# Reordering VectorE's opening and moving the first inverse root to GpSimd in a one-core macaron block

## The diff under test

Three edits. The helper `rsqrt` goes; for the first input GpSimd computes the inverse root with its addition and its power, in a new function `inverse_deviation` that `layer_norm` calls too; GpSimd waits for the first moments (`mv_ready` 1), and VectorE waits for the root through a new semaphore `root_ready`. And in VectorE's opening stream `moments(0, 1)` stands behind `low_weights(0)`, `low_weights(1)`, `split_xt(0)` and `low_weights(2)`, with `low_weights(1)` now ahead of `split_xt(0)`.

```diff
-        def rsqrt(engine, link):
-
-            link(engine.tensor_scalar(vhalf[:, :], mv[:, :, 1], EPS, None, ALU.add))
-            link(engine.tensor_scalar(rstd[:, :].bitcast(i32), vhalf[:, :].bitcast(i32), -0.5, RSQRT_MAGIC, ALU.mult, ALU.add))
-            link(engine.tensor_scalar(vhalf[:, :], vhalf[:, :], -0.5, None, ALU.mult))
-            for _ in range(3):
-                link(engine.tensor_tensor(newton[:, :], rstd[:, :], vhalf[:, :], ALU.mult))
-                link(engine.tensor_tensor(newton[:, :], newton[:, :], rstd[:, :], ALU.mult))
-                link(engine.scalar_tensor_tensor(rstd[:, :], newton[:, :], 1.5, rstd[:, :], ALU.add, ALU.mult))
...
+            def inverse_deviation():
+
+                link(nc.gpsimd.tensor_scalar(vhalf[:, :], mv[:, :, 1], EPS, None, ALU.add))
+                return nc.gpsimd.tensor_tensor(rstd[:, :], vhalf[:, :], inverse_root[:, :], ALU.pow)
+
             def layer_norm(n, b):
 
                 pool.wait_ge(mv_ready, n + 1)
-                link(nc.gpsimd.tensor_scalar(vhalf[:, :], mv[:, :, 1], EPS, None, ALU.add))
-                link(nc.gpsimd.tensor_tensor(rstd[:, :], vhalf[:, :], inverse_root[:, :], ALU.pow))
+                link(inverse_deviation())
...
             link(nc.gpsimd.memset(inverse_root[:, :], -0.5))
+            pool.wait_ge(mv_ready, 1)
+            inverse_deviation().then_inc(root_ready, 1)
             layer_norm(1, 1)
...
             moments(0, 0)
-            v.wait_ge(mv_ready, 1)
-            rsqrt(nc.vector, link)
+            v.wait_ge(root_ready, 1)
             for t in range(NT):
                 i = nc.vector.tensor_scalar(XN[:, 0, t, :], X[:, t, :], mv[:, t, 0:1], rstd[:, t:t + 1],
                                             ALU.subtract, ALU.mult)
             i.then_inc(xn_ready, 1)
+            low_weights(0)
+            low_weights(1)
+            split_xt(0)
+            low_weights(2)
             moments(0, 1)
-            low_weights(0)
-            split_xt(0)
-            low_weights(1)
-            low_weights(2)
             router_shift(0)
```

More of the change, by code:

```diff
@@ L27, in macaron_block @@
     EPS = 1e-5
-    RSQRT_MAGIC = float(0x5F3759DF)
     SPAN = P * (NT * (NT + 1) // 2)
@@ L52, in macaron_block @@
         stats, mv, rstd = sb("stats", [P, NT, 6]), sb("mv", [P, NT, 2]), sb("rstd", [P, NT])
-        vhalf, newton, inverse_root = sb("vhalf", [P, NT]), sb("newton", [P, NT]), sb("inverse_root", [P, NT])
+        vhalf, inverse_root = sb("vhalf", [P, NT]), sb("inverse_root", [P, NT])
         XN = sb("XN", [P, 2, NT, D])
@@ L95, in macaron_block @@
         va_set = sem("va_set")
-        mv_ready = sem("mv_ready")
+        mv_ready, root_ready = sem("mv_ready"), sem("root_ready")
         xn_ready, xt_ready, xh_ready, xl_ready = sem("xn_ready"), sem("xt_ready"), sem("xh_ready"), sem("xl_ready")
```

## The program it belongs to

```
x = x + 0.5 * moe(layernorm(x))      # 8 experts, top 2, and a gated shared expert
x = x + attention(layernorm(x))      # 16 heads, causal, ALiBi
x = x + 0.5 * moe(layernorm(x))      # the same weights again

layernorm(x) = (x - mean(x)) / sqrt(var(x) + 1e-5)     # over the last 128
moe(x): probs = softmax(x @ router_w); the two largest probs weigh
        silu(x @ w1[e]) @ w2[e]; plus sigmoid(x @ gw) * ((silu(gate) * up) @ down)
```

## Baseline

| | |
|---|---|
| median of 3 runs | 324.27 us (324.04 to 324.76) |
| profiled execution | 322.91 us |
| its span, first to last instruction | 320.8 us |
| TensorE busy | 286.1 us, 89% of the span |
| VectorE busy | 253.4 us, 79% |
| ScalarE busy | 171.5 us, 53% |
| GpSimd busy | 124.4 us, 39% |
| mean granted TensorE clock | 0.973 of full speed |

### Its profile

How to read it: one execution, slowest core, us unless ns; L and a number is a source line. 1 busy time by engine, 2 the same in 40 slices (tenths; PEclk the granted TensorE clock), 3 DMA queues, 4 the chain that set the end, 5 groups by cost and what they waited for, 6 DMA issues and landing times.

```text
span 320.8 us, 7148 instructions
## 1 busy us (share of the span) xinstructions
PE 286.1 (89%) x2328; PEld 185.2 (58%) x2328; DVE 253.4 (79%) x1061; ACT 171.5 (53%) x326; POOL 124.4 (39%) x253
## 2 busy tenths in 40 slices
PE   0398998998995998999899999999999999999994
PEld 0387886996762534334343344233444798889894
DVE  4459899788999688897969989999621698988775
ACT  2233234432422678875878978787888343324330
POOL 0367243605134145547315533484733342420200
PEclk9999999999999579998999999999999999999999
DMA  6820000362031014421104411110000001000011
GB/s 179 217 34 1 2 0 4 121 199 76 1 135 65 1 54 148 144 62 52 40 15 149 150 53 54 53 53 4 4 2 3 0 2 33 2 11 25 1 33 35
DMA packets 20668, 17.73 MB, mean 55 GB/s; under 512 B 2460, under 2 KB 19420, under 8 KB 20572
## 3 DMA queue, kind: packets, MB, share of 16 engines
q1 hardware_dynamic: 19912, 17.05, 17.7%
q10 hardware_dynamic: 720, 0.23, 0.3%
HBM read 9.74 MB, written 7.34 MB: 53 GB/s over the span
## 4 chain that ended last, share of the span: by engine, by line
PE 58%; DVE 19%; issue 7%; POOL 7%; ACT 4%; DMA 2%; SPq 1%; DVEq 0%; POOLq 0%; ACTq 0%
PE bank L841 14%; PE bank L971 10%; PE bank L939 8%; PE bank L779 7%; DVE X L638 6%; PE bank L780 5%; PE bank L781 5%; DVE masked_s L706 4%; POOL probs L373 2%; DVE stats L575 2%; PE bank L912 2%; DMA X<-in_x 2%; PE bank L981 2%; ACT probs L483 2%; PE bank L994 1%
## 5 line engine op out<-in xcount | busy, mean ns | idle before, releaser
L706 DVE CUSTOM_DVE_ANT_0 masked_s<-bank,causal_sb 128x512 f32<-128x512 f32 (+3 forms) x256 | 109.8, 486 | 13.5 <-PE bank L912 13.2
L483 ACT ACTIVATE probs<-bank 128x512 f32<-128x512 f32 x160 | 89.8, 602 | 28.3 <-PE bank L939 27.4
L638 DVE SCALAR_TENSOR_TENSOR X<-bank,coef,X 128x128 f32<-128x128 f32 x288 | 80.7, 343 | 21.1 <-PE bank L841 14.6
L841 PEld LDWEIGHTS bank<-w_sb,act 128*128 128x128 f32 x512 | 67.8, 193 | 5.9
L841 PE MATMUL bank<-w_sb,act 128*128 128x128 f32 x512 | 68.1, 276 | 0.0
L373 POOL TENSOR_SCALAR_AFFINE_SELECT probs<-probs 128x512 f32<-128x512 f32 x64 | 39.8, 635 | 68.5 <-ACT probs L483 68.5
L912 PE MATMUL bank<-KA,QA 54*128 54x512 bf16 (+3 forms) x256 | 59.1, 318 | 6.9 <-DVE smax L706 6.0
L422 ACT ACTIVATE act<-bank 128x512 f32<-128x512 f32 x72 | 41.8, 594 | 40.2 <-PE bank L781 40.2
L939 PE MATMUL bank<-QA,KA 57*128 57x128 bf16 (+3 forms) x256 | 59.2, 317 | 0.2
L971 PE MATMUL bank<-probs,VA 128*32 128x256 f32 (+2 forms) x640 | 52.8, 399 | 1.4 <-issue 0.9
L779 PE MATMUL bank<-XH,w_hi 128*128 128x512 f32 x88 | 42.8, 486 | 4.9 <-DVE gated L623 2.3
(11 more groups left out here) (83 smaller groups left out, 320.2 us busy)
## 6 DMA issues: line engine op xcount, KB each, us to landing
qk_scratch<-qk_parts SPq DMA_DIRECT2D x8, 384.0 KB, 2.6
QA<-qk_scratch SPq DMA_DIRECT2D x32, 96.0 KB, 2.2
KA<-qk_scratch SPq DMA_DIRECT2D x32, 96.0 KB, 2.3
qk_scratch<-qk_parts SPq DMA_DIRECT2D x8, 256.0 KB, 2.9
qk_scratch<-qk_parts SPq DMA_DIRECT2D x8, 128.0 KB, 2.8
QA<-smaxT SPq DMA_DIRECT2D x64, 3.0 KB
out_x<-X SPq DMA_DIRECT2D x4, 256.0 KB, 2.3
X<-in_x SPq DMA_DIRECT2D x3, 256.0 KB, 6.6
```

What stands on the lines that cost most here:

```text
L483: nc.scalar.activation(dst, src, ACT.Exp).then_inc(exp_done, 1)
L638: m = nc.vector.scalar_tensor_tensor(X[:, b * NT + t, :], Y_BANK[i % 3][:, t * P:(t + 1) * P], coef[:, j % 2, t, n:n + 1], X[:, b * NT + t ...
L706: r = nc.vector.tensor_tensor_reduce(masked_s[:, u % 4, off:off + n], bank[:, off:off + n], causal_sb[:, S - n:S], 1.0, -3e38, ALU.add, AL ...
L841: m = nc.tensor.matmul(Y_BANK[i % 3][:, r], a, w2_sb[:, n, :], start=True, stop=True)
```

## On the chip

| | before | after |
|---|---|---|
| median, 22 runs each | 324.25 us | 321.89 us |
| profiled execution | 322.91 us | 318.92 us |
| its span | 320.8 us | 317.2 us |
| its time beside the span | 2.11 us | 1.72 us |
| instructions | 7148 | 7138 |

What follows compares the result with a forecast made beforehand. The opening's waits up to the first accumulation were taken as the bound; the order's 2.7 us, cut to 1.9 by GpSimd's layer norm, with nothing for the root, gave 324.27 - 1.9 = 322.4 us, range 321.3 to 324.2.

Steps and rivals of the forecast that it cites:

- The bound: Opening: the start of the first accumulation (L638) decides; what the opening wins should reach the end whole.
- The order: VectorE's opening: `low` starts 2.7 us earlier; GpSimd's layer norm ahead of `lead` cuts the gain to 1.9 us.
- The root's price on the path: First input's moments' end to XN, root on GpSimd: 1.66 us, so XN starts 0.76 us earlier.
- Worth nothing: The faster root in the opening: 0.8 us of slack before `low`, so 0.8 us slower would not change the time.
- I carry its difference to the median unchanged: Execution time outside the span, 2.1 us, and its 1.36 us distance to the median: taken as unmoved by the change.
- The shared resource: VectorE's two-input work meets GpSimd's layer norm, 13.9 to 17: only `ex` may wait, 1.04 us at most, without delaying `lead`.
- `rest` missing the subtraction: `rest` misses the subtraction's 14.80 start, waits until 15.84; `lead` about 17.5, gain 1.3 us, time 322.9; chance 0.10.
- GpSimd was ready: Rival, opening: GpSimd not ready for arithmetic at 5 us; up to 0.8 us late loses nothing, worst 329.0; chance 0.10.
- The load of a freshly loaded kernel: GpSimd's first call pays about 6 us: add at 6.8 counted from the memset, or 326.8 us counted from the call.
- The 0.5 us of gain: Gain left if GpSimd's load counts from the first memset and delays the first add to 6.8: time 323.7.
- Low clock: Rival: one more half-speed stretch costs at most 1.8 us (324.2), one fewer gives 320.6; chance 0.06 each.
- the forecast's sign of being wrong: Profile after: the forecast is wrong if, among other signs, the clock's low stretches differ in number.

Runs made afterwards that it cites:

- late-transfer kernels: Kernels that issue the second batch's X behind everything of the experts, as before does; medians 324.25 us for before and 321.89 us for the changed kernel.
- root only: The changed kernel with VectorE's old opening order, root on GpSimd; run twice: 322.70 us (ratio 0.9945) and 323.41 us (0.9961 of before).
- order only: The kernel before with VectorE's opening reordered and its own root kept on VectorE; 322.93 us, ratio 0.9941 to before.
- root twice: The changed kernel with the first root computed twice on GpSimd, one after the other; 321.88 us, ratio 0.9967 to before.

## Looking back

### Why the prediction was right, and where it was off

*The bound.* Right. The gain is decided by when the first accumulation starts, and it reaches the second batch's `shifted` whole (2.70 and 2.71 us) and ScalarE's instructions up to 112 us; behind that the clock's low stretches lie over it in the two profiles. At one granted clock 1.85 us of the 2.00 are left in the span.

*The order.* Right, and by its own working. The forecast's 1.9 us measured 2.00 against the same landing (10.71 less 8.71); the 0.09 above it is GpSimd's quicker second add, which the forecast kept at its length of before. The landing itself I had taken as fixed at 11.80; it came anywhere from 11.09 to 12.35 in the late-transfer kernels.

*The root's price on the path.* 1.66 us forecast, from the moments' end to XN; it measured 1.57 (4.84 to 6.41). "Worth nothing" needs two corrections. In the opening it held for the landing that the forecast took: nothing of the root arrives in root only or between order only and the change, and root twice found 0.9 us of slack at 11.74. But the slack goes with the landing: at 11.09 `low` started at 12.40, only about 0.25 us behind TensorE, so with a still earlier one the root would count. The other correction lies outside the opening.

*The step that failed in size* is the first paragraph: "I carry its difference to the median unchanged", the 2.1 us beside the span. Without the 12 VectorE instructions they were 1.72 instead of 2.11 in the two profiled executions (1.68 to 1.79 against 2.04 to 2.16 in all): 0.39 us that the sum put at nothing. With it the sum is 2.00 + 0.39 = 2.39 us, and the medians differ by 2.36. Without it the forecast stood 0.5 us above the measured time, inside its range. The sum being this close is partly luck: the interval of the ratio is 1.9 to 3.4 us, and at one granted clock it is 1.85 + 0.39 = 2.24.

*The shared resource.* Right in its direction and in its case: `shifted`, w_lo and `rest` went free beside the power, `ex` stood until the subtraction ended, and it cost nothing. What the forecast priced at 0.10, `rest` missing the subtraction, happened in two experiments and cost 0.6 us there. The Trainium skill, "SBUF — State Buffer", section "Who interferes with whom", says that whoever starts first holds the shared pair for its whole instruction. The traces agree for the 512-wide operations in both directions (`rest` 1.03 us behind a subtraction; a subtraction of 1.43 instead of 1.04 beside w_lo); for the power only in one, and there once: behind w_lo it took 1.53, and w_lo behind it took its usual 0.68. So the engines here meet not only through semaphores, as the opening section has it.

*The rivals.* GpSimd was ready: its first add began 0.17 us behind the moments' end and took 0.24, its first power 1.04. The load of a freshly loaded kernel that the Trainium skill, "GPSIMD Engine Reference", section "Instruction dispatch", prices at about 6 us doesn't show in any run here. The 0.5 us of gain that the forecast left beside that load, counted from the memset, don't follow from its own working: 1.7 us late less 0.8 of slack leaves 1.0. Low clock: the forecast's sign of being wrong did appear, since before's profile has a low stretch more than the changed kernel's, and it made 1.46 us there (the lead grows from 2.00 to 3.46), within the 1.8 that the forecast priced. But the number of low stretches differs from execution to execution of one kernel, before and after alike, so it spread the times, and at one granted clock the gain stands.

### What to carry over

Before moving work in a hand-written stream, ask what the instruction in front is waiting for: here XL was runnable at 10.33 and stood until 13.15 behind a step that waited for a transfer. Either moving the waiting step back or issuing the transfer earlier gave the gain, and both together gave no more, because then GpSimd's layer norm and VectorE's softmax met in the shared resource. Count a gain at the point where all paths meet again, not where the moved instruction starts. And measure such a change against the event that it hangs on, since the event itself moved by 1.0 us between two executions of one kernel.

### What was not expected of the hardware

- The time beside the span fell from a range of 2.04 to 2.16 us to one of 1.68 to 1.79 with 12 of 1061 VectorE instructions removed, and rose to 2.07 and 2.12 with 12 others added. One more VectorE instruction did nothing, nor did two more on GpSimd.
- The power on 128x4 values takes 1.04 us, but a VectorE operation on two SBUF operands that starts 0.1 us into it isn't held (`shifted` took 0.19 at 13.71 in order only, with the power from 13.62); the other way round the power took 0.49 us more, once (1.53 less 1.04).
- A transfer of the same size, issued at the same place of the program, let its reader start at 11.20 in one execution of the changed kernel and at 12.24 in another; it was issued at 4.92 and at 6.56.
